# Passes without an inner loop, transposes side by side, and the sums for the routing inside the last layer

## The chip, the cores and the metric

The kernel runs on one core of one Trainium2 chip. The metric is the device time in microseconds (us) of one execution. The engines are PE (TensorE; PEld is its weight load), DVE (VectorE), ACT (ScalarE), POOL (GpSimd) and SP, whose queue issues most DMAs.

## What is computed

There are 16 images of 1024 tokens and 128 channels. A conv stage (group norm and windowed attention) makes t from x. Four layers of local attention with a relative position bias, each followed by a feed-forward part with a depthwise conv, turn a normalised t into a. Then t + a is normalised to u, and each pair of images (2048 tokens) is sent through the two of eight experts that its mean token selects.

```python
t = x + conv_attention(group_norm(x))
a = layer_norm(t)
for i in range(4):                       # odd layers on rows rolled by 32
    h = ln1(a)
    q, k, v = h @ Wqkv[i]                # 8 heads of 32, windows of 64
    rel = rel_shift((q + rpb) @ (pos @ Wrel[i]).T)
    a = a + (softmax((q + rcb) @ k.T / sqrt(32) + rel) @ v) @ Wout[i]
    g = relu(dwconv3(ln2(a) @ W1[i]))
    a = a + g @ W2[i]
t2 = t + a
u = layer_norm(t2)
p = softmax(mean_over_tokens(u) @ Wr)    # a row per group of tokens, scaled by capacity
w, e = top_k(p, 2)
y = sum_k w[k] * (gelu(u @ W1[e[k]]) @ W2[e[k]])
out = t2 + gamma * layer_norm(y + u) + beta
```

The routing is done here per image. `t2` is the residual of the block around the experts.

## The kernel before

All work is in pairs of images: 2048 tokens are 16 tiles of 128 rows, in 4 blocks (NB) of 4 tiles (TPB). A layer is 8 passes, one pass a pair. A pass (`pair()`) has two parts that every engine walks in the same written order, with semaphores between engines.

The attention of a pass has 16 steps n (a head pair hp and a block b) and 3 more to drain. In a step PE issues, in the order of `pe_attention`: position matmuls of a later step (`pe_rel`, L535, placed by the table REL_AT, at most two groups a step), transposes of the position logits into PSUM (`pe_bias`, L571, step n+1), scores on top of them (`pe_scores`, L587), the second position group, transposes of the probabilities (`pe_probs`, L599, step n-2), and values (`pe_values`, L612, step n-3). DVE takes the maximum (L1111), subtracts it into S (L1115), and divides values by their sum (L1128). ACT copies position logits (L868) and probabilities (L899). Between these DVE does the statistics (n = 6 to 9) and the normalisation (n = 13 to 16) of the next pair. `pe_bias` of n+1 and `pe_probs` of n-2 both wait for s_taken, which DVE's subtraction raises.

Then comes a list of jobs, BETWEEN: T and P to V make the next pass's operands, O and A finish the attention, N to F are the feed-forward part (F is PE's L517 and DVE's add L1174 into xr), R is a position group of the next pass.

```python
def of_layer(l, *last):
    with eng.Fori(0, (pairs - 1) // 2) as b:
        for q in range(2):
            pair(l, l * pairs + b * 2 + q, BETWEEN)
```

Each engine has a loop over the first three layers. In a layer three turns of this inner loop make six passes, and two passes are written out behind it. The last layer is written the same way behind the layer loop. So every third and fifth pass of a layer starts behind a jump back.

SP loads the next pair's rows xs, the residual rows xr (L1562 for the experts), and stores the result of a pass in scratch rows `a_scr` (the rolled layers need 6 DMAs for it).

Behind the last layer comes the sums phase. For each pair SP loads a and t, DVE's `dve_u` adds them into t2 (L1211, 2048 columns), takes statistics (L1014, L1019) and normalises to u (L1025), POOL makes the reciprocal deviations (L1372, L1374), PE multiplies u by ones (L698), ACT copies the sums (L971). Then the routing (L703 to L1249) and the experts. For a pair PE transposes u (L725), and runs W1 (L740) and W2 (L751); DVE adds u to the result, takes statistics and normalises again (L1259 to L1274); POOL scales W2 by the routing weights (L1483, L1485), adds the bias to u (L1496) and beta to t2 (L1502). `dve_moe` begins with `dve_u` of the next pair, since u and t2 were not kept. SP loads a and t of pair b+2 once u is ready, then the weights of pair b+1 (L1667 to L1670), then stores (L1681).

## Time and profile before

| | us |
|---|---|
| median of 3 runs (lowest, highest) | 5063.73 (5054.89, 5065.64) |
| the profiled execution | 5025.48 |
| its span | 5023.1 |
| conv stage and start of the layers, to the first pass's end | 710.2 |
| four layers, to the last add of F | 4559.0 |
| sums and routing, to the first expert matmul | 4696.2 |

The mean granted TensorE clock over the span is 0.946. The profiled execution took 38 us less than the median of the three runs; the parts below it are in its own time. The rows of the profile are further down.

### The profile page before, as it was taken

How to read it: one execution, taken by the hardware profiler on the slowest of the kernel's cores; microseconds unless marked ns; L12 is line 12 of the kernel's file. 1: busy time of each engine (PE TensorE's matmuls, PEld its weight loads, DVE VectorE, ACT ScalarE, POOL GpSimd, SP SyncE). 2: the span in 40 equal slices, each digit the busy share in tenths (PEclk: the TensorE clock that was granted, in tenths of full speed). 3: DMA queues.
4: the chain of work that ended last, by engine and by line, in shares of the span. 5: the costliest groups of instructions: out<-in, count | busy, mean ns of one | idle time of the engine just before them, and what ended most of it. 6: DMA issues, size and time to landing. Idle time of an engine off the chain costs nothing.

```text
span 5023.1 us, 170328 instructions
## 1 busy us (share of the span) xinstructions
PE 4466.3 (89%) x69572; PEld 3515.5 (70%) x69572; DVE 3810.3 (76%) x9225; ACT 2139.9 (43%) x3774; POOL 985.8 (20%) x1285
## 2 busy tenths in 40 slices
PE   7999699999988999999899999998899999995677
PEld 6777577777767777777777777776777777775555
DVE  6888777777777777777777777777777777767798
ACT  3333344444444444444444444444444444441232
POOL 4444111111111111111111111111111111103565
PEclk9999899999999999999989999999999999996788
DMA  2222211111111111111111111111111111114442
GB/s 64 67 67 71 58 45 45 45 45 45 45 51 48 45 45 45 45 45 45 51 48 45 45 45 45 45 45 51 48 45 45 45 45 45 45 41 123 124 107 72
DMA packets 401622, 271.82 MB, mean 54 GB/s; under 512 B 20125, under 2 KB 382869, under 8 KB 400885
## 3 DMA queue, kind: packets, MB, share of 16 engines
q1 hardware_dynamic: 380405, 194.26, 14.4%
q10 hardware_dynamic: 20480, 67.13, 5.7%
q8 instruction: 537, 8.80, 0.7%
q14 instruction: 200, 1.64, 0.1%
HBM read 133.40 MB, written 60.82 MB: 39 GB/s over the span
## 4 chain that ended last, share of the span: by engine, by line
PE 59%; DVE 16%; issue 10%; ACT 10%; DMA 2%; POOL 1%; SPq 1%; ACTq 1%; DVEq 0%; POOLq 0%
PE ps L535 12%; PE ps L612 7%; PE ps L587 7%; PE ps L599 6%; PE ps L571 5%; PE ps L485 5%; PE ps L517 4%; DVE Vd L1069 3%; ACT qf L831 3%; PE ps L551 3%; PE ps L459 2%; PE ps L430 2%; ACT kT L841 2%; PE ps L408 1%; PE ps L463 1%
## 5 line engine op out<-in xcount | busy, mean ns | idle before, releaser
L1111 DVE TENSOR_REDUCE mx<-ps 128x8 f32<-128x512 f32 x640 | 438.8, 686 | 467.7 <-PE ps L587 418.9
L535 PE MATMUL ps<-QA,RA 128*128 128x32 bf16 x8192 | 678.6, 178 | 80.6 <-ACT kT L841 28.8
L1372 POOL TENSOR_SCALAR rstd<-mv 128x4 f32<-128x4 f32 x384 | 99.5, 259 | 3251.3 <-DVE mv L1019 3115.9
L535 PEld LDWEIGHTS ps<-QA,RA 128*128 128x128 bf16 x8192 | 628.9, 96 | 119.2 <-issue 37.7
L899 ACT ACTIVATE PT<-ps 128x512 f32<-128x512 f32 x640 | 381.6, 596 | 744.9 <-PE ps L599 744.9
L535 PE MATMUL ps<-QA,RB 128*128 128x32 bf16 x8192 | 672.5, 177 | 14.2 <-issue 14.1
L535 PE MATMUL ps<-QC,RC 128*128 128x32 bf16 x8192 | 672.4, 177 | 4.1 <-issue 4.1
L535 PEld LDWEIGHTS ps<-QC,RC 128*128 128x128 bf16 x8192 | 629.0, 96 | 15.0 <-issue 15.0
L535 PEld LDWEIGHTS ps<-QA,RB 128*128 128x128 bf16 x8192 | 631.4, 97 | 6.9 <-issue 5.9
L1115 DVE TENSOR_TENSOR S<-ps,mx 128x512 f32<-128x512 f32 x640 | 442.7, 692 | 21.9
L612 PE MATMUL ps<-Vd,PT 128*64 128x66 f32 (+1 forms) x10240 | 445.0, 230 | 11.9 <-issue 5.9
L612 PEld LDWEIGHTS ps<-Vd,PT 128*64 128x64 f32 x10240 | 357.4, 139 | 120.7 <-issue 109.5
L599 PE MATMUL ps<-ident,S 128*128 128x128 f32 x2560 | 423.4, 289 | 8.7 <-DVE S L1115 8.7
L1374 POOL TENSOR_TENSOR rstd<-rstd,power 128x4 f32<-128x4 f32 x384 | 399.4, 1040 | 32.2 <-POOL rstd L1372 0.3
L587 PE MATMUL ps<-kT,qf 32*64 32x64 f32 x16384 | 393.8, 228 | 6.9 <-issue 6.9
L430 PE MATMUL ps<-xT,w_att 128*128 128x512 f32 x576 | 315.2, 630 | 86.5 <-DVE Vd L1069 58.1
L587 PEld LDWEIGHTS ps<-kT,qf 32*64 32x64 f32 x16384 | 315.6, 137 | 105.0 <-issue 104.9
L868 ACT ACTIVATE xT<-ps 128x512 f32<-128x512 f32 x256 | 153.0, 598 | 518.4 <-PE ps L535 518.4
L868 ACT ACTIVATE relT<-ps 128x512 f32<-128x512 f32 x256 | 152.4, 595 | 442.9 <-PE ps L535 442.9
L447 PE MATMUL ps<-w_att,xT 128*128 128x256 f32 (+1 forms) x1280 | 292.0, 368 | 41.5 <-DVE Vd L1069 24.4
L599 PEld LDWEIGHTS ps<-ident,S 128*128 128x128 f32 x2560 | 277.0, 143 | 57.7 <-issue 17.6
L447 PEld LDWEIGHTS ps<-w_att,xT 128*128 128x128 f32 x1280 | 217.0, 191 | 136.9 <-ACT Vd L847 52.9
(177 smaller groups left out, 9402.1 us busy)
## 6 DMA issues: line engine op xcount, KB each, us to landing
xs<-a_scr SPq DMA_DIRECT2D x80, 512.0 KB, 6.6
xr<-a_scr SPq DMA_DIRECT2D x80, 512.0 KB, 6.7
a_scr<-xr SPq DMA_DIRECT2D x64, 512.0 KB, 3.3
QC<-QA ACTq DMA_DIRECT2D x64, 256.0 KB, 3.7
QA<-QA ACTq DMA_DIRECT2D x64, 256.0 KB, 3.6
QC<-kE ACTq DMA_DIRECT2D x64, 256.0 KB, 3.6
QA<-kE ACTq DMA_DIRECT2D x64, 256.0 KB, 4.4
Vd<-t_scr SPq DMA_DIRECT2D x32, 512.0 KB, 7.0
```

Source lines behind the costliest of these rows:

```text
L430: nc.tensor.matmul(ps[2 * (k % 2)][:, :], wqc if lt is None else wq[c], xT[:, blk(b)], start=True, stop=True).then_inc(q_ready.sem, 1)
L447: last = nc.tensor.matmul(ps[k % 4][:, j * cols:(j + 1) * cols], xT[:, n * P:(n + 1) * P], w, start=True, stop=True, skip_group_check=True)
L485: last = nc.tensor.matmul(ps[6 + k % 2][:, j * P:(j + 1) * P], oT[:, c, n * P:(n + 1) * P], w[c], start=False, stop=c == len(w) - 1, skip_ ...
L535: last = nc.tensor.matmul(dst, r[:, hp, 2 * (WIN - 1 - t):2 * (2 * WIN - 1 - t)], q[:, hp // 2, hp % 2, t, :], start=i == 0, stop=i == 2, ...
L587: ins = nc.tensor.matmul(ps[1 + m % 3][WIN * w2:WIN * (w2 + 1), j * P + WIN * h:j * P + WIN * (h + 1)], qf[r, c, w * WIN:(w + 1) * WIN], k ...
L599: last = nc.tensor.transpose(ps[4 + n % 2][:, j * P:(j + 1) * P], S[:, n % 3, j * P:(j + 1) * P], ident[:])
L612: last = nc.tensor.matmul(ps[6 + n % 2][WIN * w2:WIN * (w2 + 1), j * P:j * P + cols], PT[:, n % 2, j * P + WIN * w2:j * P + WIN * (w2 + 1) ...
L868: nc.scalar.activation(relT[hp % 2][:, :, tb * TB:(tb + 1) * TB], ps[0][:, :].rearrange("p (t w) -> p w t", w=NW), ACT.Copy)\
L899: nc.scalar.activation(PT[:, m % 2, :], ps[4 + m % 2][:, :], ACT.Exp).then_inc(pt_taken.sem, 1)
L1111: own.made(nc.vector.tensor_reduce(mx[:, n % 2, :], bank, AX_X, ALU.max))
L1115: nc.vector.tensor_tensor(S[:, n % 3, :].rearrange("p (a s) -> p a s", s=WIN), bank, mx[:, n % 2, :].unsqueeze(2).to_broadcast([P, 8, WIN] ...
L1374: nc.gpsimd.tensor_tensor(part, part, power[:, 0:TPB], ALU.pow).then_inc(done.sem, 1)
```

## The change

1. The inner loop over passes is gone: the loop over three layers holds 8 passes, and the last layer's 8 passes are written out behind it.
2. In a step, `pe_probs` is moved ahead of `pe_scores` and of the second position group, right behind `pe_bias`. The position group R4 leaves step 0 and becomes the last job of BETWEEN; R5 takes step 0, and R6 has step 1 alone.
3. t is stored with 32 rows more per image, so that rolled rows can be read (two more small stores per conv pass). In the last layer each pass loads the t rows into the buffer of xn and adds them to xr (job B, DVE). In the next pass's attention DVE takes statistics of it (n = 2 to 5) and normalises it in place (n = 7 to 10), POOL makes the reciprocal deviations, PE sums (step 12, 16 matmuls), and ACT copies the sums. SP stores t2 and u instead of a, 2 DMAs each, and loads the next xr only behind the sum. Pair 7's statistics and sum come behind the last pass.
4. The experts load u and t2. `dve_u` and POOL's reciprocals for it are gone. SP loads pair b+2 once pair b's result is ready, stores it un-rolled in 6 DMAs, and then issues the weights of b+2.

```diff
 BETWEEN = jobs("T0 O0 O1 T1 A0 O2 O3 T2 T3 A1 N0 A2 A3 Q0 Q1 X0 Q2 N1 Q3 X1 N2 N3 X2 P0 P1 V0 H0 P2 X3 V1 H1 "
-               "P3 H2 V2 V3 H3 P4 V4 V5 H4 V6 V7 H5 M0 M1 H6 H7 Y0 Q4 Q5 Y1 Q6 M2 Q7 M3 Y2 F0 R0 p0 F1 R1 "
-               "p1 Y3 R2 p2 F2 R3 F3")
+               "P3 H2 V2 V3 H3 P4 V4 V5 H4 V6 V7 H5 M0 M1 H6 H7 Y0 Q4 Q5 Y1 Q6 M2 Q7 M3 Y2 B0 B1 B2 B3 F0 R0 p0 F1 R1 "
+               "p1 Y3 R2 p2 F2 R3 F3 R4")
...
-REL_AT = {4: 0, 5: 1, 6: 1, 7: 2, 8: 4, 9: 5, 10: 6, 11: 6, 12: 8, 13: 9, 14: 10, 15: 10}
+REL_AT = {5: 0, 6: 1, 7: 2, 8: 4, 9: 5, 10: 6, 11: 6, 12: 8, 13: 9, 14: 10, 15: 10}
...
+USTATS_AT = 2
+UNORM_AT = 7
+USUM_AT = 12
...
+                if n == USUM_AT and p:
+                    pe.wait_ge(rel_taken.sem, rel_taken.at(lt, NSTEP))
+                    pe_usum(pe, p - 1)
                 if n < NSTEP and lt is None:
                     pe_conv_scores(pe, it, n)
                 if n < NSTEP and lt is not None:
                     if n + 1 < NSTEP:
                         pe_bias(pe, it, lt, n + 1)
-                    pe_scores(pe, it, lt, n)
-                for m in rels[1:]:
-                    pe_rel(pe, it, lt, m)
                 if 2 <= n < NSTEP + 2:
                     if n == 2 and lt is not None:
                         pe.wait_ge(xo_ready.sem, xo_ready.at(lt, 0))
                     pe_probs(pe, it, n - 2)
+                if n < NSTEP and lt is not None:
+                    pe_scores(pe, it, lt, n)
+                for m in rels[1:]:
+                    pe_rel(pe, it, lt, m)
...
-            def of_layer(l, *last):
-                with eng.Fori(0, (pairs - 1) // 2) as b:
-                    for q in range(2):
-                        pair(l, l * pairs + b * 2 + q, BETWEEN)
-                if pairs % 2 == 0:
-                    pair(l, l * pairs + pairs - 2, BETWEEN)
-                pair(l, l * pairs + pairs - 1, *last)
-
             with eng.Fori(0, layers - 1) as l:
-                of_layer(l, BETWEEN, l + 1)
-            of_layer(layers - 1, END)
+                for b in range(pairs - 1):
+                    pair(l, l * pairs + b, BETWEEN)
+                pair(l, l * pairs + pairs - 1, BETWEEN, l + 1)
+            l = layers - 1
+            for p in range(pairs):
+                pair(l, l * pairs + p, BETWEEN if p < pairs - 1 else END, None, p)
...
+        def pe_usum(pe, p):
+
+            pe.wait_ge(u_ready.sem, u_ready.at(p, NB))
+            for i in range(2):
+                for n in range(8):
+                    last = nc.tensor.matmul(ps[0][:, 2 * i:2 * i + 2], xr[:, 8 * i + n, :], ones[:, 0:2],
+                                            start=n == 0, stop=n == 7, skip_group_check=True)
+                last.then_inc(usum_ready.sem, 1)
...
+        def act_usum(act, p):
+
+            act.wait_ge(usum_ready.sem, usum_ready.at(p, 2))
+            for i in range(2):
+                nc.scalar.activation(usum[:, p * 2 + i:p * 2 + i + 1], ps[0][:, 2 * i:2 * i + 1], ACT.Copy, scale=1.0 / TOK)\
+                    .then_inc(usum_taken.sem, 1)
...
+                            if p is not None and (job, k) == ("R", 0):
+                                act.wait_ge(tt_added.sem, tt_added.at(p, NB))
...
+        def dve_ustats(dve, own, p, b):
+
+            if b == 0:
+                dve.wait_ge(xo_ready.sem, xo_ready.at((layers - 1) * pairs + p, NB))
+            for n in range(TPB):
+                last = nc.vector.bn_stats(stats[:, b * TPB + n, :], xr[:, b * TPB + n, :])
+            own.made(last)
+            own.wait()
+            for n in range(TPB):
+                last = nc.vector.bn_aggr(umv[:, b * TPB + n, :], stats[:, b * TPB + n, :])
+            last.then_inc(m_stats.sem, 1)
+
+        def dve_unorm(dve, p, b):
+
+            dve.wait_ge(m_rstd.sem, m_rstd.at(p, b + 1))
+            if b == 0:
+                dve.wait_ge(stored_2, p * 32 + 32)
+            for n in range(b * TPB, (b + 1) * TPB):
+                last = nc.vector.tensor_scalar(xr[:, n, :], xr[:, n, :], umv[:, n, 0:1], urstd[:, n:n + 1],
+                                               ALU.subtract, ALU.mult)
+            last.then_inc(u_ready.sem, 1)
 
...
+                if p and USTATS_AT <= n < USTATS_AT + NB:
+                    dve_ustats(dve, own, p - 1, n - USTATS_AT)
+                if p and UNORM_AT <= n < UNORM_AT + NB:
+                    dve_unorm(dve, p - 1, n - UNORM_AT)
...
+            if job == "B" and p is not None:
+                if k == 0:
+                    dve.wait_ge(tt_in.sem, tt_in.at(p, 32))
+                part = tt[:, k * TPB:(k + 1) * TPB, :].rearrange("p n c -> p (n c)")
+                nc.vector.tensor_tensor(xb, xb, part, ALU.add).then_inc(tt_added.sem, 1)
...
-        def dve_u(dve, own, n, j, q):
-
-            dve.wait_ge(m_in[q].sem, m_in[q].at(j, 64))
-            own.made(nc.vector.tensor_tensor(t2[q], tm[q], xm[q][:, :, :], ALU.add))
-            own.wait()
-            for k in range(NB):
-                dve_stats(dve, own, t2[q], k, m_stats)
-            for k in range(NB):
-                dve_norm(dve, n, t2[q], un[q], k, m_rstd, u_ready)
...
-                dve_u(dve, own, pairs + b0 + 1, pairs // 2 + j + q, 1 - q)
...
+                def last_pass(p, par):
+                    lt = p + (layers - 1) * pairs
+                    if p < pairs - 1:
+                        sp.wait_ge(xn_ready.sem, xn_ready.at(lt, NB))
+                        sp_load(sp, a_scr, (p + 1) * (2 * ROWS) + par * SHIFT, ROWS)
+                    if p:
+                        sp.wait_ge(u_ready.sem, u_ready.at(p - 1, NB))
+                        store_xr(u_scr, p - 1, stored_u)
+                        sp.wait_ge(usum_ready.sem, usum_ready.at(p - 1, 2))
+                        sp.wait_ge(stored_u, p * 32)
+                    else:
+                        sp.wait_ge(stored_a, pairs * 32 + lt * 96)
+                    sp_load_xr(sp, a_scr, p * (2 * ROWS) + par * SHIFT, ROWS)
+                    if p < pairs - 1:
+                        sp.wait_ge(xT_ready.sem, xT_ready.at(lt + pairs + 1, NB))
+                    else:
+                        sp.wait_ge(o_ready.sem, o_ready.at(lt + pairs, NSTEP))
+                        load_moe(0, 0)
+                    for i in range(2):
+                        sp.dma_start(tt[:, i * 8:(i + 1) * 8, :], tile_rows(t_scr, p * (2 * TROWS) + i * TROWS + par * SHIFT))\
+                            .then_inc(tt_in.sem, 16)
+                    sp.wait_ge(xo_ready.sem, xo_ready.at(lt, NB))
+                    store_xr(t2_scr, p, stored_2)
+
+                for l in range(layers - 1):
                     par = l % 2
...
+                sp.wait_ge(u_ready.sem, u_ready.at(pairs - 1, NB))
+                store_xr(u_scr, pairs - 1, stored_u)
+                sp.wait_ge(usum_ready.sem, usum_ready.at(pairs - 1, 2))
+                sp.wait_ge(stored_2, pairs * 32)
+                sp.wait_ge(stored_u, pairs * 32)
...
+                load_moe(1, 1)
...
                 def experts(b0, j, q, following):
-                    if not last_pairs(j):
-                        sp.wait_ge(u_ready.sem, u_ready.at(pairs + b0, NB))
-                        apart(sp)
-                        load_moe(b0 + 2, q)
                     if following:
                         load_experts(b0 + 1, 1 - q)
                     sp.wait_ge(out_ready.sem, out_ready.at(b0, NB))
+                    apart(sp)
+                    if not last_pairs(j):
+                        load_moe(b0 + 2, q)
                     for i in range(2):
-                        sp.dma_start(tile_rows(out, b0 * PTOK + i * TOK), yo[q][:, i * 8:(i + 1) * 8, :])\
+                        first = b0 * PTOK + i * TOK
+                        n = 8 * i + 7
+                        sp.dma_start(out[bass.ds(first + SHIFT, 7 * P), :].rearrange("(n p) c -> p n c", p=P),
+                                     yo[q][:, 8 * i:n, :]).then_inc(yo_free[q].sem, 16)
+                        sp.dma_start(out[bass.ds(first + SHIFT + 7 * P, P - SHIFT), :], yo[q][0:P - SHIFT, n, :])\
                             .then_inc(yo_free[q].sem, 16)
+                        sp.dma_start(out[bass.ds(first, SHIFT), :], yo[q][P - SHIFT:P, n, :]).then_inc(yo_free[q].sem, 16)
```

On PE, a late attention step of a pass outside the loops; `ident` is the identity of a transpose, `S` the probabilities, `kT,qf` the scores' operands, `osb` the attention's result. Before:

```order
L565 REGISTER_ALU
L571 MATMUL ps<-ident,xT 128x64x2 x4
L587 MATMUL ps<-kT,qf 64x64 x16
L599 MATMUL ps<-ident,S 128x128 x4
L612 MATMUL ps<-Vd,PT 64x66 x8
L459 MATMUL ps<-ident,osb 128x128 x4
```

And now:

```order
L577 REGISTER_ALU
L583 MATMUL ps<-ident,xT 128x64x2 x4
L611 MATMUL ps<-ident,S 128x128 x4
L599 MATMUL ps<-kT,qf 64x64 x16
L624 MATMUL ps<-Vd,PT 64x66 x8
L471 MATMUL ps<-ident,osb 128x128 x4
```

The transposes of S stood between the scores and the values; they now follow the transposes of the position logits.

On DVE, in the last layer, one step that has the next pair's statistics (`xs`). Before:

```order
L1014 BN_STATS stats<-xs 128x6 x4
L1019 BN_AGGR mv<-stats 128x2 x4
L1111 TENSOR_REDUCE mx<-ps 128x8
L1115 TENSOR_TENSOR S<-ps,mx 128x512
L1126 RECIPROCAL rden<-ps 128x8
L1128 TENSOR_TENSOR osb<-ps,rden 128x4x64
```

And now, with the pair before it in `xr`:

```order
L1062 TENSOR_SCALAR xr<-xr,umv,urstd 128x128 x4
L1036 BN_STATS stats<-xs 128x6 x4
L1041 BN_AGGR mv<-stats 128x2 x4
L1155 TENSOR_REDUCE mx<-ps 128x8
L1159 TENSOR_TENSOR S<-ps,mx 128x512
L1170 RECIPROCAL rden<-ps 128x8
L1172 TENSOR_TENSOR osb<-ps,rden 128x4x64
```

Four normalisations of a block stand ahead of the statistics and of the next step's maximum.

On PE, the sums. Before, the loop's end behind the last layer (`osb` holds u there) and the routing's matmul:

```order
L698 MATMUL ps<-ones,osb 128x2 x8
L696 REGISTER_ALU
L698 MATMUL ps<-ones,osb 128x2 x8
L701 ISA
L692 REGISTER_ALU
L692 COMPARE_AND_BRANCH
L703 MATMUL ps<-wr,usum 16x8
```

And now, inside the last layer's attention from the second pass on:

```order
L599 MATMUL ps<-kT,qf 64x64 x16
L624 MATMUL ps<-Vd,PT 64x66 x8
L708 MATMUL ps<-ones,xr 128x2 x16
L583 MATMUL ps<-ident,xT 128x64x2 x4
L611 MATMUL ps<-ident,S 128x128 x4
L599 MATMUL ps<-kT,qf 64x64 x16
```

The sums of one pair stand between two steps, ahead of step 13's transposes in this engine's order.

## Rows read from the trace of the kernel before

**Rows 1.** The page, part 1: busy time, share of the span, instructions of each engine

```profile
PE 4466.3 (89%) x69572; PEld 3515.5 (70%) x69572; DVE 3810.3 (76%) x9225; ACT 2139.9 (43%) x3774; POOL 985.8 (20%) x1285
```

**Rows 2.** Windows over the 8 passes behind a loop's jump: their sum and mean

```profile
sum 1016.74, PE 934.75 PEld 741.52 DVE 739.57 ACT 455.15 POOL 127.79; mean PE 116.84 PEld 92.69 DVE 92.45 ACT 56.89 POOL 15.97
```

**Rows 3.** Windows over 12 straight passes, second, fourth, sixth of each layer: their sum

```profile
sum 1452.52, PE 1349.33 PEld 1064.33 DVE 1107.33 ACT 682.43 POOL 183.89; mean PE 112.44 PEld 88.69 DVE 92.28 ACT 56.87 POOL 15.32
```

**Rows 4.** Timeline, PE, first transposes behind a jump: start, busy, [idle before <-releaser]

```profile
1835.55 0.65 PE L571 MATMUL ps<-ident,relT 128*128 128x128 f32 x4 [1.71 <-issue]
```

**Rows 5.** Timeline, PE, one late attention step and the start of the next

```profile
2006.06 0.66 PE L571 MATMUL ps<-ident,xT 128*128 128x128 f32 x4
2006.64 0.69 PE L587 MATMUL ps<-kT,qf 32*64 32x64 f32 x32
2007.26 0.66 PE L599 MATMUL ps<-ident,S 128*128 128x128 f32 x4
2007.85 0.69 PE L612 MATMUL ps<-Vd,PT 128*64 128x66 f32 x16
2008.47 0.66 PE L459 MATMUL ps<-ident,osb 128*128 128x128 f32 x4
2008.96 0.60 PE L571 MATMUL ps<-ident,xT 128*128 128x128 f32 x4
2009.49 0.69 PE L587 MATMUL ps<-kT,qf 32*64 32x64 f32 x32
```

**Rows 6.** Groups, the position matmuls: busy, mean ns | idle before, releasers

```profile
L535 PE MATMUL ps<-QA,RA 128*128 128x32 bf16 x8192 | 678.6, 178 | 80.6 <-ACT kT L841 28.8 <-ACT relT L868 23.4 <-ACT xT L868 22.0
```

**Rows 7.** Timeline, DVE, one group of statistics and what follows it

```profile
1990.66 0.86 DVE L1014 BATCH_NORM_STATS2 stats<-xs 128x6 f32<-128x128 f32 x4
...
1991.96 0.66 DVE L1111 TENSOR_REDUCE mx<-ps 128x8 f32<-128x512 f32 x1
```

**Rows 8.** Timeline, ACT, one image's sum copied out behind its eight matmuls

```profile
4659.11 0.17 ACT L971 ACTIVATE usum<-ps 128x1 f32 x1 [3.24 <-PE ps L698]
```

**Rows 9.** Window in the sums: us, PE, PEld, DVE, ACT, POOL, PEclk, DMA, GB/s

```profile
4640.00:4660.00 20.00, 13.98 (x64) 13.80 (x64) 16.40 (x64) 0.68 (x4) 5.01 (x8) 0.50 0.50 126
```

**Rows 10.** Timeline, from the last pass's end to the first expert matmul

```profile
4558.30 0.69 DVE L1174 TENSOR_TENSOR xr<-ps,xr 128x512 f32<-128x512 f32 x1 [1.31 <-PE ps L517]
...
4585.26 4.16 DVE L1025 TENSOR_SCALAR osb<-Vd,mv,rstd 128x128 f32<-128x128 f32 x16
...
4673.79 0.21 PE L703 MATMUL ps<-wr,usum 128*16 128x8 f32 x2 [0.55 <-ACT usum L971]
...
4696.22 4.24 PE L740 MATMUL ps<-xT,QA 128*128 128x512 f32 x5 [0.62 <-DMA QC<-in_moe_b]
```

**Rows 11.** Timeline, PE, the second pair's experts

```profile
4726.18 1.91 PE L725 MATMUL ps<-ident,osb 128*128 128x128 f32 x16
4727.95 0.70 PE L740 MATMUL ps<-osb,QA 128*128 128x512 f32 x1
...
4756.08 0.60 PE L725 MATMUL ps<-ident,relT 128*128 128x128 f32 x4
```

**Rows 12.** Timeline, SP's queue: out stores, a pair's loads, the weights' issues

```profile
4744.75 1.05 SPq L1681 DMA_DIRECT2D out<-work  x2
4746.17 1.03 SPq L1562 DMA_DIRECT2D xr<-a_scr  x1
...
4754.03 0.90 SPq L1667 DMA_DIRECT2D QA<-in_moe_w  x1
...
4758.81 0.33 SPq L1670 DMA_DIRECT2D QC<-in_moe_b  x1
...
5017.56 1.00 SPq L1681 DMA_DIRECT2D out<-work  x2
```

**Rows 13.** Timeline, DVE and POOL: a pair's normalisation among the experts

```profile
4795.61 8.45 DVE L1025 TENSOR_SCALAR osb<-Vd,mv,rstd 128x128 f32<-128x128 f32 x16
4797.36 4.56 POOL L1502 TENSOR_TENSOR Vd<-Vd,row 128x2048 f32<-128x2048 f32 x1
```

214 lines of the change are left out of this document (101 added, 113 removed).

## The prediction

> **What bounds it now.** The busy shares come first: PE is busy 89% of the span and DVE 76% [rows 1]. The question is then which of them sets the pace where, so I cut the layers into windows, from one pass's last add to the next. Twelve straight passes, those with code of their own on both sides, take 1452.52 / 12 = 121.04 us each, of which PE works 112.4 and DVE 92.3 [rows 3]. The eight passes that begin behind a jump of the inner loop take 1016.74 / 8 = 127.09 [rows 2]; ACT and DVE work as long in them as in the others, PE shows 4.4 more. So in the 32 passes PE is the bound, with DVE idle 121.0 - 92.3 = 28.7 us a pass. Behind the last layer it is otherwise: from the last add's end (4558.99) to the first expert matmul (4696.22) pass 137.2 us [rows 10] in which PE has only the sums to do, and DVE and the loads set the pace. Among the experts both alternate.
>
> **The change, part by part.** The sum is made against the profiled execution (5025.48 us), which lies 38 below the median of the runs; the difference is then taken off the median.
>
> **Inner loop.** Eight passes lose their jump. The stall that the rows show right at the jump is 1.71 us [rows 4], 13.7 us for eight. The windows show more: (127.09 - 121.04) x 8 = 48 [rows 2, 3]. The excess goes with the jump in all eight windows, and PE's own busy time carries most of it, so it is not a wait on DVE or on a load that would stay. I take 48, with 14 as the lower bound. A pass that is now straight is priced as the twelve that are straight already. The layer loop's two jumps stay. The Trainium skill, "Runtime: NRT & Kernel Launch", section "Instruction fetch mechanics", says that a taken branch to a target that has not been fetched waits for that fetch, while straight code is fetched ahead. The 1.71 us agree; by the stall alone the part would be worth 14 us, by the windows 48.
>
> **Transposes side by side.** A block of four transposes between matmuls takes 2006.64 - 2006.06 = 0.58 us and 2007.85 - 2007.26 = 0.59, together 1.17. Two blocks side by side take 2009.49 - 2008.47 = 1.02 [rows 5]. A join saves 0.15. Steps 2 to 15 have one, 14 a pass: 14 x 32 x 0.15 = 67 us. What takes the transposes' place beside scores and values costs nothing more in my sum: the turn from scores to position matmuls is already there in the old steps. No wait is added, since the bias of n+1 waits for the same subtraction as the probabilities. Bounds: 0, if the saving is only moved to the new neighbours (scores directly ahead of values), and 67.
>
> **Position groups.** PE waits ahead of a group's first matmul 80.6 us in all for ACT's copies, in parts of 28.8, 23.4 and 22.0 [rows 6]. The last two, for the two buffers of position logits, are where two groups stand in one step. Step 1's pair is parted, and R4 goes to the end of BETWEEN, so that ACT copies it while DVE does the pass's last add. One of three such pairs goes, and the wait at the pass's start with R4; I take 22 us off, the smaller of the two parts; bounds 0 and 45. Because some steps are set by DVE (those with normalisation), part of what PE saves comes back as a wait for DVE; I take 15 of the 67 + 22 back. Sum of the two: -74.
>
> **Last layer.** PE gets 16 matmuls for a pair's sum. Eight take 3.24 + 0.17 = 3.41 us [rows 8], but at a granted clock of 0.50 [rows 9], the lower of its two levels; inside the attention the clock must be near full, as its mean over the span is 0.946. At the full clock 16 cost about 3.4 us, 7 times: +24. DVE gets 4 x 1.30 for statistics [rows 7], 4.16 for 16 normalisations [rows 10] and at most 4 x 0.69 for the added t (the price of the same add from PSUM [rows 10]), 12.1 us a pass, in 28.7 idle ones. The steps they are put in mostly have a position group, which is PE's time; only where they have none (n = 3 and 7) will PE wait, for which I take 4 us over the layer. Bounds: 0, and 5 us a pass if the idle time is in the wrong place, 35. ACT's two copies are 0.17 each; POOL's eight operations are beside 15 busy us of 121 [rows 3]. SP's loads: t is needed only at B0, tens of us behind its issue; xr is issued behind the sum at n = 12 and needed at A0, six steps and more later, 18 us at 3 a step [rows 5]. Stores fall from 6 DMAs to 4. In all +28.
>
> The waits that this adds are: DVE at n = 7 for t2's store, with step 8's maximum queued behind it and PE's next transposes behind that; PE at n = 12 for the last normalisation (n = 10), with step 13's transposes behind it; ACT ahead of R0 for the added t, with PE's next position groups behind it. Each is due two steps or more after what it waits for was issued, at least 6 us; the store has six steps, some 20. If the normalisations slip by two steps, PE stands for them at n = 12, which is in the 5 us.
>
> The extra stores of t in the conv passes go to SP beside other work; if that cover is gone they cost 1.4 for two, as the out stores do [rows 12], 8 x 1.4 = 11. I take 0.
>
> **The sums phase.** 137.2 us go. What is left of it is for pair 7 alone: statistics 5.2, normalisation 4.2, an allowance of 1 for POOL's link between them, sums 6.8 (two images at the half clock of [rows 8, 9]), and some 4 for SP's loads of the router's weights, which now stand behind the sum (half of what four loads take in [rows 12]), so the routing's first matmul at about +21; from there to W1 22.4, as before (4673.79 to 4696.22 [rows 10]). 43.5 are left: -94. Bounds -85 and -100.
>
> **Experts.** From W1's first matmul to the last store pass 5017.56 - 4696.22 = 321.3 us [rows 10, 12]. PE's own work for a pair is 28.1 (4727.95 to 4756.08) and 1.8 for transposing u (4726.18 to 4727.95) [rows 11], 29.9. What goes is `dve_u`: statistics 5.2, a normalisation of 8.45 [rows 13], and an add over 2048 columns (4 x 0.69), some 16 us of DVE per pair. After it DVE has about 8 us of adds and statistics (4 x (0.69 + 1.30)) and the last normalisation: 4.16 + 8 x 0.69 = 9.7 alone, and up to twice that beside POOL, as 8.45 against 4.16 shows [rows 13, 10]. That is below 29.9. The other ring goes over SP: result ready, four loads (7.9 from 4746.17 to 4754.03), six stores at 0.7 (4.3), eight weights' issues (5.1) [rows 12], together 17.3, then a pair on PE (28.1), then the last normalisation with 3 us ahead of it (13 to 22): 58 to 67 for two pairs, 29 to 34 a pair. I take 31.5. First pair 30 + 7 x 31.5 + 12 for the end = 262.5: -59. Six stores instead of two at the very end add 4 x 0.7: +3. Bounds: 30 a pair, -69; 36 a pair, -27. On the 8.45 us, the Trainium skill ("SBUF — State Buffer", section "SBUF: two separate sides") says that DVE and GpSimd take a shared pair of ports in turn, and that the loser stands still for the whole instruction. Row and rule agree; by the rule the last normalisation, which then lies beside POOL's work for the next pair, would take the full 20 us, and the pair 33 rather than 31.5.
>
> Sum: -48 - 74 + 28 - 94 - 59 + 3 = -244, so 4782 for an execution like the profiled one, and 5063.7 - 244 = **4820** at the median.
>
> **Rivals.**
>
> **Joining gains nothing.** PE's saving shown in one place [rows 5] may belong to what stands ahead of it, and the new pair scores and values may pay it back. Then the part is worth only the position groups' 22 less some: 4820 + 60 = 4880. Against it: the 0.15 is seen with the same kinds of neighbours. Chance 0.12.
>
> **The experts stay at 35 to 36 a pair**, as the ring over SP and the contended normalisation add up: 4820 + 7 x 4 = 4848. For it: the ring's upper end is 34 from rows. Chance 0.18.
>
> **DVE sets the last layer's pace**: 5 us a pass rather than 0.6: 4820 + 31 = 4851. For it: 12 us are put into steps of which some have DVE work longer than PE's. Against: 28.7 idle. Chance 0.1.
>
> **More than forecast**: windows, joins and position groups all at their best, -52 - 90 - 69 - 100: about 4770. Chance 0.1.
>
> **Slower: straight code doesn't arrive in time.** PE's code nearly doubles, and each pass of it is now met once or three times. Instructions already come by DMA, jumps or not. To undo 244 us each of the 32 passes would have to lose 7.6 us more to it. The twelve straight passes speak against: they have PE at 112.4 of 121.0. What would speak for it is idle time before PE with no releaser, spread over a pass. At 10 us a pass the result is 4820 + 320 = 5140. Chance 0.03.
>
> **How the numbers follow.** The forecast itself has 0.46, with 4790 to 4850 as its own range. The range of 4755 to 4890 takes in the other cases but the slower one. No change within 0.2% (about 10 us, what a measurement can tell here) would need a loss of some 240 us that no row points to: 0.01. Slower 0.03, faster 0.96.
>
> **What would show it.** The windows of passes 3 and 5 come down to the others'; a straight pass of layers 0 to 2 takes 118.5 to 119.5 instead of 121; the two transpose blocks of a step take 1.0 together; a last-layer pass takes 3 to 5 us more than one of layer 2; the last add of F to W1 takes 43 us, not 137; the expert stores come every 31 to 32 us instead of 39. It would be wrong if PE showed more idle time in the straight passes than before, if the joined blocks still took 1.17, or if W1 waited for weights for more than 2 us a pair.

## The result and the profile after

The changed kernel takes 4921.37 us at the median of 4 runs (4919.28 to 4932.14), the kernel before 5059.31 over 4 runs: ratio 0.974 (0.9705 to 0.9775). It is faster by 138 us, not by the 244 forecast, and 31 us above the range. The profiled execution took 4920.59 us, its span is 4918.8 us; against the profiled execution before (5025.48, a short one of its runs) that is 105 us. By stage, between the two profiled executions, in us:

| | before | changed | difference | forecast |
|---|---|---|---|---|
| four layers, from the first pass's end to the last add | 3848.8 | 3869.9 | +21 | -94 |
| from there to the first expert matmul | 137.2 | 43.5 | -94 | -94 |
| from there to the span's end | 326.9 | 294.5 | -32 | -56 |

So the gain lies behind the layers; the layers themselves took no less time. The profiled execution before had a granted clock of 0.946, the executions of that kernel that ran beside the experiments 0.931 to 0.942, so at the median some of its layers' time is longer than in this table.

The page of the changed kernel, part 1, as in [rows 1]. DVE has lost 126 us of work, PE 67.

```profile
PE 4399.6 (89%) x69572; PEld 3527.6 (72%) x69572; DVE 3684.5 (75%) x8857; ACT 2131.2 (43%) x3774; POOL 949.7 (19%) x1221
```

Windows as in [rows 2, 3], pass by pass from one last add to the next, of the changed kernel. First the six passes of the first three layers that stood behind the inner loop's jump, then twelve other passes of these layers (second, fourth, sixth and seventh), then passes 2 to 7 of the last layer: their sums and means.

```profile
sum 721.47, PE 670.78 PEld 539.68 DVE 554.37 ACT 340.40 POOL 95.19; mean PE 111.80 PEld 89.95 DVE 92.39 ACT 56.73 POOL 15.87
...
sum 1455.02, PE 1343.11 PEld 1084.14 DVE 1108.84 ACT 680.39 POOL 190.82; mean PE 111.93 PEld 90.34 DVE 92.40 ACT 56.70 POOL 15.90
...
sum 788.80, PE 718.42 PEld 587.28 DVE 618.59 ACT 341.62 POOL 127.69; mean PE 119.74 PEld 97.88 DVE 103.10 ACT 56.94 POOL 21.28
```

A pass behind a former jump takes 721.47 / 6 = 120.2 us, the others 121.3; the same eighteen passes took 126.8 and 121.4 before. (The 127.1 and 121.0 of [rows 2, 3] are means over other sets, with the last layer in them.) So the jump is gone, but the straight passes take as long as before. A last-layer pass takes 788.80 / 6 = 131.5, which is 10 above an ordinary pass where 4 were forecast. PE works 7.8 us more in it than in an ordinary one; the 16 sum matmuls should have made 3.4.

From the last pass's add to the first expert matmul (timeline, DVE and PE), as in [rows 10]:

```profile
4580.12 0.69 DVE L1229 TENSOR_TENSOR xr<-ps,xr 128x512 f32<-128x512 f32 x1 [1.31 <-PE ps L529]
...
4603.69 0.20 PE L715 MATMUL ps<-wr,usum 128*16 128x8 f32 x2 [6.18 <-DMA row<-in_moe_rows]
...
4624.34 7.89 PE L752 MATMUL ps<-xT,QA 128*128 128x512 f32 x12 [15.17 <-DMA QC<-in_moe_b]
```

4624.34 - 4580.81 = 43.5 us, as forecast in the sum; its two halves, to the routing's first matmul and from there to W1, are 22.9 and 20.7 where 21 and 22.4 were put. The experts' timeline, SP's queue and PE around the third pair:

```profile
4677.64 1.01 SPq L1603 DMA_DIRECT2D xs<-u_scr  x2
4682.51 1.57 SPq L1743 DMA_DIRECT2D out<-work  x1
...
4689.55 0.38 SPq L1728 DMA_DIRECT2D QA<-in_moe_w  x1
...
4687.74 3.44 PE L737 MATMUL ps<-ident,xs 128*128 128x128 f32 x16 [2.72 <-DMA Vd<-t_scr]
4697.00 3.78 PE L752 MATMUL ps<-xT,QA 128*128 128x512 f32 x4 [5.81 <-DMA QC<-in_moe_b]
```

SP starts at 4677.64, when the first pair's result is ready, with the third pair's loads, then the stores, and 12 us later the weights; PE's W1 of the third pair waits for them until 4697.00. Two pairs take 4697.00 - 4624.34 = 72.7 us, 36 a pair. This is the rival of the prediction, not its 31.5. Over all eight pairs the starts of W1 are 35.4 us apart.

### The profile page after: what moved, and what is told of

The parts are those of the page before. It is cut to its first block, busy times and chain, and to the rows that moved or that the text cites. A ratio compares the mean times of both kernels' runs of the same rounds, so it can differ in the third digit from the quotient of the medians.

```text
span 4918.8 us, 167454 instructions
## 1 busy us (share of the span) xinstructions
PE 4399.6 (89%) x69572; PEld 3527.6 (72%) x69572; DVE 3684.5 (75%) x8857; ACT 2131.2 (43%) x3774; POOL 949.7 (19%) x1221
## 4 chain that ended last, share of the span: by engine, by line
PE 56%; DVE 19%; ACT 10%; issue 9%; SPq 2%; DMA 1%; POOL 1%; ACTq 1%; DVEq 0%; POOLq 0%
PE ps L547 11%; PE ps L599 6%; PE ps L624 6%; PE ps L611 5%; PE ps L497 5%; PE ps L583 5%; PE ps L529 4%; DVE Vd L1113 4%; ACT qf L846 3%; PE ps L563 3%; ACT kT L856 2%; PE ps L442 2%; PE ps L752 2%; PE ps L471 2%; DVE QC L1136 1%
## 5 line engine op out<-in xcount | busy, mean ns | idle before, releaser
L1411 POOL TENSOR_SCALAR rstd<-mv 128x4 f32<-128x4 f32 x320 | 84.4, 264 | 2782.1 <-DVE mv L1041 2536.9
L611 PE MATMUL ps<-ident,S 128*128 128x128 f32 x2560 | 410.5, 285 | 9.6 <-DVE S L1159 9.6
L442 PE MATMUL ps<-xT,w_att 128*128 128x512 f32 x576 | 322.2, 643 | 79.5 <-DVE Vd L1113 46.9
L1413 POOL TENSOR_TENSOR rstd<-rstd,power 128x4 f32<-128x4 f32 x320 | 332.1, 1038 | 26.7 <-POOL rstd L1411 0.2
L611 PEld LDWEIGHTS ps<-ident,S 128*128 128x128 f32 x2560 | 311.2, 147 | 33.2 <-issue 20.2
```

Of the source, the lines that this page charges most:

```text
L442: nc.tensor.matmul(ps[2 * (k % 2)][:, :], wqc if lt is None else wq[c], xT[:, blk(b)], start=True, stop=True).then_inc(q_ready.sem, 1)
L611: last = nc.tensor.transpose(ps[4 + n % 2][:, j * P:(j + 1) * P], S[:, n % 3, j * P:(j + 1) * P], ident[:])
L1413: nc.gpsimd.tensor_tensor(part, part, power[:, 0:TPB], ALU.pow).then_inc(done.sem, 1)
```

## The experiments

The twelve kernels below are called e1 to e12, in the order of their sections. The ratios are to the kernel before, run on the same chip; the changed kernel's own is 0.974. A difference of 0.001 is 5 us, and an interval reaches some 0.002 to 0.004 to either side. A difference of two ratios carries both intervals, some 0.005 in all, so only differences of 20 to 25 us and more are clear of the measurement; smaller ones rest on the trace alone. The trace of a kernel is one execution: in the changed kernel and in e3, e7 and e9, whose first three layers are the same code, passes 2 to 7 of these layers take 120.9, 121.3, 121.5 and 121.9 us on average, so there a difference of 1 us a pass between two kernels is not clear either.

### Passes written out alone

The kernel before, with this in `all_pairs` and no other edit:

```diff
-                of_layer(l, BETWEEN, l + 1)
-            of_layer(layers - 1, END)
+                for b in range(pairs - 1):
+                    pair(l, l * pairs + b, BETWEEN)
+                pair(l, l * pairs + pairs - 1, BETWEEN, l + 1)
```

> The kernel before with its passes written out and nothing else. Theory A (the jump was paid by the passes behind it): the eight passes behind a jump come down from 127.1 to about 121 us, the other passes stay, and the time falls by 45 to 52 us, to about 5010. Theory B (straight code pays part of it back as waits of PE for instructions, spread over all passes): the passes behind a jump come down as well, but the other straight passes grow by 1 us or more, and the time falls by 10 to 25 us.

4996.22 us, ratio 0.9899 (0.9859 to 0.9938): 51 us faster by the ratio, 58 by the medians on its chip, 38 between the profiled executions. The windows of the six passes behind the former jump, and of the other twelve:

```profile
sum 734.90, PE 685.68 PEld 544.00 DVE 553.88 ACT 341.24 POOL 95.81; mean PE 114.28 PEld 90.67 DVE 92.31 ACT 56.87 POOL 15.97
...
sum 1463.74, PE 1366.73 PEld 1081.95 DVE 1107.95 ACT 682.54 POOL 190.29; mean PE 113.89 PEld 90.16 DVE 92.33 ACT 56.88 POOL 15.86
```

122.5 and 122.0 us, where the same passes took 126.8 and 121.4: the jumped passes come down to the others', so theory A holds in the time. The others stand 0.6 us higher, which one profile can't tell from nothing; theory B's part is not shown. What a jump cost beyond its 1.71 us of standing is to be seen in two neighbouring passes of the kernel before, a straight one and one behind a jump (windows; the third number from the end is the granted clock):

```profile
2721.22:2841.14 119.92, 111.97 (x1936) 88.03 (x1932) 92.19 (x209) 56.87 (x100) 15.26 (x20) 0.99 0.18 47
2841.14:2970.50 129.36, 119.26 (x1960) 94.93 (x1962) 92.47 (x209) 56.87 (x100) 15.99 (x20) 0.92 0.18 44
```

In the eight windows of [rows 2] the granted clock is 0.92 to 0.99, in the twelve of [rows 3] 0.96 to 1.00. So the 4.4 us that PE works more behind a jump go with the lower clock there.

### The old order in a step

The changed kernel, with `pe_scores` and the second position group put back ahead of `pe_probs`.

> The changed kernel with the old order in a step: scores and the second position group ahead of the probabilities' transposes. Theory A (a join saves 0.15 us wherever PE sets a step's pace, and nothing in the six or so steps where DVE does): about 1.6 us a pass come back, the time rises by 45 to 55 us over that of the changed kernel, to about 4970. Theory B (the join itself saves nothing, its saving returns between scores and values): the time stays within 10 us of 4921.

4965.79 us, ratio 0.9828 (0.9793 to 0.9863): 44 us slower than the changed kernel. Theory A in the time, a little under its bounds. In the changed kernel's trace the two blocks take 3356.56 - 3355.59 = 0.97 us, where they took 1.17 [rows 5]. A late step there (timeline, PE):

```profile
3355.59 0.60 PE L583 MATMUL ps<-ident,xT 128*128 128x128 f32 x4
3356.03 0.60 PE L611 MATMUL ps<-ident,S 128*128 128x128 f32 x4
3356.56 0.69 PE L599 MATMUL ps<-kT,qf 32*64 32x64 f32 x32
```

Steps 13 to 15 have a normalisation, and there DVE sets 2.92 us a step in both kernels. In steps 6 to 13 of the first three layers, at the full clock, the time from one maximum of DVE to the next shows what a join is worth there: steps 6, 10, 12 and 13 take 0.15 us less than in the old order and step 7 takes 0.39 less, but steps 8, 9 and 11 take 0.29, 0.05 and 0.16 more. That is 0.5 us a pass for eight joins, where 8 x 0.15 = 1.2 were forecast; part of the saving comes back, probably because the scores now stand later in the step. The clock makes a part of the 44 us too. The fourth pass of the second layer in the changed kernel and in this one, and then the fifth in both (windows; the granted clock is the third number from the end):

```profile
1947.21:2066.95 119.74, 111.16 (x1951) 89.55 (x1948) 92.36 (x208) 56.70 (x100) 15.96 (x20) 0.99 0.18 47
1959.40:2082.99 123.59, 114.20 (x1951) 90.91 (x1948) 92.10 (x209) 56.80 (x100) 15.96 (x20) 0.97 0.18 45
...
2066.95:2186.81 119.86, 110.95 (x1951) 89.33 (x1948) 92.37 (x208) 56.70 (x100) 15.78 (x20) 0.99 0.18 47
2082.99:2201.37 118.38, 112.44 (x1951) 88.82 (x1948) 92.02 (x209) 56.80 (x100) 15.81 (x20) 0.99 0.18 47
```

Where the clock is 0.99 in both, PE works 1.5 us more in the old order, but the pass is not longer. It is longer where the clock is lower, which with the old order is the case in 15 of these 18 passes, in the changed kernel in 9. That the order changes the time is shown; that it does so by 0.15 us a join is not.

### One tile of eight in the sums

`for n in range(8)` becomes `range(7, 8)` in the sums of the first seven pairs; the routing rests on one tile an image.

> The changed kernel, in which the sums inside the last layer take one tile of each image instead of eight: 2 matmuls instead of 16 for each of 7 pairs; the routing of these images then rests on one tile. Statistics, normalisation, waits, loads and stores stay. Theory A (the burst of thin matmuls, and the lower clock behind it, cost 7 to 8 us a pass): the last layer's passes 2 to 7 come down from about 131 to 124 us, the granted clock stays near 1.0 behind the sums, and the time falls by 45 to 55 us, to about 4870. Theory B (DVE's added work sets these passes): they come down by less than 3.5 us, and the time falls by 10 to 24 us.

4879.94 us, ratio 0.9672 (0.9631 to 0.9713): 34 us faster than the changed kernel by the ratios, 41 by the medians, under theory A's 45 to 55 and above theory B's 24. The windows of last-layer passes 2 to 7:

```profile
sum 748.66, PE 679.68 PEld 551.30 DVE 617.91 ACT 341.90 POOL 126.78; mean PE 113.28 PEld 91.88 DVE 102.98 ACT 56.98 POOL 21.13
```

124.8 us instead of 131.5: 6.7 a pass, where theory A had 7 to 8. Theory A. Its mechanism shows in the changed kernel's windows around the sums of one pass (us, PE, PEld, DVE, ACT, POOL, granted clock, DMA, GB/s):

```profile
4128.00:4130.00 2.00, 1.89 (x17) 1.92 (x18) 1.80 (x4) 0.00 (x0) 0.00 (x0) 1.00 0.53 153
4130.00:4132.00 2.00, 2.00 (x16) 2.00 (x15) 0.00 (x0) 0.00 (x0) 0.00 (x0) 0.76 0.94 278
4132.00:4134.00 2.00, 2.00 (x11) 1.83 (x10) 0.00 (x0) 0.23 (x2) 0.00 (x0) 0.50 0.34 101
4134.00:4136.00 2.00, 2.00 (x48) 1.72 (x48) 0.65 (x1) 0.60 (x1) 0.00 (x0) 0.50 0.18 38
4136.00:4138.00 2.00, 2.00 (x16) 1.75 (x12) 1.27 (x4) 0.00 (x0) 0.00 (x0) 0.54 0.85 258
4138.00:4140.00 2.00, 2.00 (x56) 1.80 (x55) 1.16 (x2) 0.60 (x2) 0.00 (x0) 1.00 0.93 237
```

And the sums themselves, PE's timeline: 4.31 us and 1.18 of waiting for DVE's last normalisation.

```profile
4128.11 4.31 PE L708 MATMUL ps<-ones,xr 128*128 128x2 f32 x32 [1.18 <-DVE xr L1062]
```

The granted clock, 1.00 before, falls within the burst to 0.50, the lower of its two levels, and stays there for 6 to 7 us, most of them the next steps' ordinary work. So it is in all seven bursts of the last layer's passes, with a lower stretch of 7 to 14 us.

### The weights first

In SP's `experts`, the weights of pair b+2 once pair b's last matmuls are done:

```diff
-                    if following:
-                        load_experts(b0 + 1, 1 - q)
+                    if not last_pairs(j):
+                        sp.wait_ge(z_ready.sem, z_ready.at(b0, NB))
+                        sp.wait_ge(ub_ready.sem, ub_ready.at(b0, 2))
+                        apart(sp)
+                        load_experts(b0 + 2, q)
                     sp.wait_ge(out_ready.sem, out_ready.at(b0, NB))
...
                 load_experts(0, 0)
+                load_experts(1, 1)
```

> The changed kernel, in which the experts' weights of pair b+2 are issued once pair b's second matmuls are done, ahead of its loads and stores. Theory A (the ring over SP's queue, with the weights behind the loads and stores, sets 35.9 us a pair): W1 no longer waits 11 to 13 us at every second pair, a pair takes 30 to 32 us, and the time falls by 28 to 38 us, to about 4888. Theory B (the slowed last normalisation beside POOL sets it, the weights only seem to): W1 waits for the loads of u at the same place, and the time falls by less than 12 us.

4891.41 us, ratio 0.9689 (0.9654 to 0.9723): 26 us faster than the changed kernel by the ratios, 30 by the medians, just clear of the measurement. Theory A. SP's queue and PE's transposes for the third pair:

```profile
4645.90 0.34 SPq L1728 DMA_DIRECT2D QA<-in_moe_w  x1
...
4667.36 2.35 SPq L1603 DMA_DIRECT2D xs<-u_scr  x2
...
4677.34 3.44 PE L737 MATMUL ps<-ident,xs 128*128 128x128 f32 x16 [2.61 <-DMA Vd<-t_scr]
```

The weights are under way 21 us ahead of the loads, and W1 follows its transposes without a wait. The seven starts of W1 after the first are 31.8 us apart on average, 35.4 in the changed kernel. What is left is the 2.6 us for the loads behind the result.

### R4 back in step 0

The changed kernel with `REL_AT = {4: 0, 5: 1, 6: 1, ...` and no R4 at the end of BETWEEN.

> The changed kernel with position group R4 back in step 0 and R5, R6 together in step 1, and no R4 at the end of BETWEEN. Theory A (R4 lay under DVE's work of the first steps for nothing, and at the end of BETWEEN it delays the next pass's first scores by 1.2 us): DVE's idle time ahead of a pass's first maximum goes from 4.0 back to 2.8 us, and the time falls by 30 to 42 us, to about 4885. Theory B (as predicted: the pair R5, R6 in one step makes PE wait 0.69 us for a buffer, on the path): the time rises by 5 to 22 us.

4935.56 us, ratio 0.9763 (0.9725 to 0.9801): 12 us slower by the ratios, 14 by the medians, not clear of the measurement. Theory A falls. Its observation was right: the idle time of DVE ahead of a pass's first maximum is 4.01 us in the changed kernel (timeline, DVE),

```profile
3312.66 0.69 DVE L1155 TENSOR_REDUCE mx<-ps 128x8 f32<-128x512 f32 x1 [4.01 <-PE ps L599]
```

and 2.77 with R4 back, as before. But what is saved there comes back in steps 2 to 5, whose maxima take 15.1 us in all instead of 13.2 in the first three layers, with R4 to R6 among PE's work. R4 costs about the same in either place; its move is worth at most the 22 us forecast.

Together with e1 (the passes written out alone) and e2 (the old order) this makes four kernels that differ by the order in a step and by R4's place in the first three layers. Their passes 2 to 7 there, on average, in us:

| | R4 in step 0 | R4 at the end of BETWEEN |
|---|---|---|
| old order | 122.1 (e1) | 122.7 (e2) |
| transposes side by side | 121.4 (this run) | 120.9 (changed kernel) |

So the joins are worth 0.8 us a pass with R4 in its old place and 1.8 with R4 moved, and both edits together 1.2 instead of the 2.3 that -74 over 32 passes makes; a difference of 1 us is at the edge of what these traces tell.

### The sums in four groups

`pe_usum` cut into blocks of four matmuls, behind step 11's values and between the parts of step 12.

> The changed kernel with the 16 sum matmuls of a pair in four groups of four, one behind step 11's values, and in step 12 one each behind the transposes, the scores and the values. Theory A (the lower clock follows from the closed burst of thin matmuls): the granted clock stays near 1.0 in and behind step 12, a last-layer pass takes about 126 to 127 us instead of 131, and the time falls by 25 to 35 us, to about 4890. Theory B (16 thin matmuls lower the clock wherever they stand): the clock still falls to 0.5 behind step 12, and the time falls by less than 12 us.

4911.13 us, ratio 0.9716 (0.9674 to 0.9758): 12 us faster by the ratios, not clear; its last-layer passes take 129.0 us, 2.5 less. Theory B: in its trace the granted clock falls to 0.50 at all seven bursts, in six of them before the last group is through, and stays there for 3 to 10 us. Apart or close, the 16 matmuls lower it.

### Few tiles in DVE's added work too

On top of e3, statistics and normalisation of one tile in four inside the last layer.

> The changed kernel with one tile of eight in the sums, as in e3_few_sums, and also one tile of four in each block of DVE's added statistics and normalisation inside the last layer; the rest of u stays as t2, so the routing and the experts get other numbers. Theory A (DVE's added work costs 2 to 3 us a pass where two additions meet in steps 6 to 9): a last-layer pass goes from 124.8 in e3_few_sums to 122 us, and the time falls by 12 to 20 us below e3_few_sums, to about 4863. Theory B (what is left above an ordinary pass is waiting for instructions or loads): it stays within 1 us a pass, and the time within 8 us of e3_few_sums.

4875.84 us, ratio 0.9653 (0.961 to 0.9696), 10 us below e3 by the ratios, 4 by the medians: not clear. The windows of last-layer passes 2 to 7:

```profile
sum 736.01, PE 677.52 PEld 548.90 DVE 582.72 ACT 341.96 POOL 126.85; mean PE 112.92 PEld 91.48 DVE 97.12 ACT 56.99 POOL 21.14
```

122.7 us against 124.8: 2.1 a pass. In e3 DVE takes 4.2 us in each of three steps in which the pair's normalisation and the next pair's statistics meet, here 3.4. That is theory A by the windows; the time can't tell.

### Three edits together

R4 back, four groups, weights first, in one kernel.

> The changed kernel with three of the edits together: R4 back in step 0, the sums in four groups, the experts' weights ahead of the loads and stores. If the three places are apart from each other, the savings add up: 4921 - 30 (weights, measured) - 36 - 30 (both expected) = 4825, with 4810 to 4850. If R4's move and the groups bring nothing, 4891, as with the weights alone.

4895.13 us, ratio 0.9687 (0.965 to 0.9725), the same as with the weights alone. R4's return takes back what the groups give, if both are worth what they were alone; neither is clear of the measurement.

### The sums' operands turned round

```diff
-                    last = nc.tensor.matmul(ps[0][:, 2 * i:2 * i + 2], xr[:, 8 * i + n, :], ones[:, 0:2],
+                    last = nc.tensor.matmul(ps[0][32 * (p // 2):32 * (p // 2) + IMGS, i * P:(i + 1) * P], ones[:, 0:IMGS],
+                                            xr[:, 8 * i + n, :], start=n == 0, stop=n == 7, skip_group_check=True)
```

> The changed kernel with the operands of the sums turned round: ones is the resting operand, and a tile of u streams past it with its 128 columns, 16 matmuls a pair as before; the sums come out as rows, which are turned into columns once, ahead of the routing (16 small matmuls more, about 4 us). Theory A (the low column count of the sum matmuls lowers the clock, and their 0.24 us each is what a weight load per tile costs): the granted clock stays near 1.0 behind the sums, a group takes about 16 x 0.145 = 2.3 us instead of 3.8, a last-layer pass about 126 us instead of 131, and the time falls by 28 to 38 us. Theory B (the clock falls because PE waits 1.2 us for the last normalisation ahead of the sums, whatever the matmuls are): it still falls to 0.5, and the time falls by 5 to 12 us.

4895.68 us, ratio 0.9701 (0.9684 to 0.9718): 20 us faster by the ratios, 26 by the medians, at the edge of what is clear and below both of theory A's bounds. The windows around one pass's sums:

```profile
3878.00:3880.00 2.00, 1.55 (x15) 1.41 (x16) 1.93 (x6) 0.00 (x0) 0.00 (x0) 1.00 0.34 107
3880.00:3882.00 2.00, 2.00 (x20) 1.62 (x17) 0.20 (x1) 0.00 (x0) 0.00 (x0) 1.00 0.95 283
3882.00:3884.00 2.00, 2.00 (x51) 1.74 (x52) 0.20 (x1) 1.02 (x3) 0.00 (x0) 1.00 0.48 143
```

The clock stays at 1.00, here and at the six other bursts, with the same number of matmuls and much the same waits ahead of them: 1.2 to 1.5 us at six bursts, none at the seventh, in both kernels. The changed kernel's burst without a wait ahead lowers the clock too. So on the clock theory A holds: what lowered it was the form of the matmuls, not the wait. The form differs in two things, the columns that stream (2 or 128) and the resting operand (a new tile of u for each matmul, or the 16 columns of ones); which of them counts is not separated. Theory A's price did not hold: 16 still take 3.65 us, not 2.3, and a last-layer pass 128.1 us, 3.3 less.

### Turned sums and the weights first

> The sums as in e9_wide_sums and the experts' weights as in e4_weights_first, the rest as changed. If both savings are apart from each other: 4921 - 30 - 33 = 4858, with 4848 to 4872. If the turned sums bring nothing, 4891.

4860.4 us, ratio 0.9634 (0.9618 to 0.9651), in the range for savings that add up.

### The loads later

In SP's passes, ahead of the load of xs (in the first three layers xr follows it):

```diff
+                        sp.wait_ge(o_ready.sem, o_ready.at(lt + pairs, 1))
                         sp_load(sp, a_scr, ...
```

> The changed kernel, in which SP issues a pass's loads of xs (and in the first three layers of xr behind them) only when step 3's values are done, some 14 us into the pass, not together with the store of the pass before. Theory A (PE's waits for no visible releaser, 49 us in the first three layers and 32 in the last, are waits for its instructions, which come late while stores, loads and ACT's copies fill the DMA engines; in the last layer the clock falls behind the longest of them): those waits shrink by half, a last-layer pass loses 3 us or more, and the time falls by 25 to 50 us, to about 4885. Theory B (straight code costs these waits whatever else moves): they stay within 10 us, and the time within 10 us of 4921.

4885.45 us, ratio 0.9687 (0.9664 to 0.9711): 27 us faster than the changed kernel by the ratios, 36 by the medians. Theory A on the time; of the waits it had half go, and it is some 40%, as follows. The loads of xs are issued some 12 us into a pass, 6 to 10 us later than in the changed kernel. PE's waits with no visible releaser (the view of waits: in all, times, longest), first in the kernel before, where L571 is a pass's start behind a jump:

```profile
PE ps L571 <- issue: 21.3, 10, 2.8
PE ps L535 <- issue: 20.4, 24, 2.3
PE ps L587 <- issue: 6.9, 11, 1.6
PE ps L612 <- issue: 5.9, 9, 1.3
PE ps L430 <- issue: 4.7, 2, 3.0
```

In the changed kernel:

```profile
PE ps L599 <- issue: 29.8, 20, 4.1
PE ps L547 <- issue: 28.2, 20, 3.0
PE ps L442 <- issue: 15.0, 8, 3.0
PE ps L583 <- issue: 9.9, 3, 4.0
PE ps L624 <- issue: 1.5, 2, 1.0
```

And with the later loads:

```profile
PE ps L547 <- issue: 18.6, 22, 1.7
PE ps L442 <- issue: 15.1, 8, 3.0
PE ps L599 <- issue: 13.3, 14, 1.9
PE ps L583 <- issue: 9.1, 3, 4.1
PE ps L624 <- issue: 3.9, 4, 1.0
```

Two kinds are to be set apart: L571 and L583, in which the starts behind jumps lie, and L430 and L442, which in the last layer make 1.7 us a pass some 100 us into it. The other waits grow from 33.2 to 59.5 us with the change, and the later loads take them to 35.8. They lie 7 to 22 us into a pass, where position groups are dense and stores, loads and ACT's copies fill the DMA engines. With the passes written out alone (e1) they are 17.8 + 9.0 + 1.1 = 27.9 us, so straight code by itself does not bring them; with R4 back (e5) they are 41.9, so R4's new place brings a part, and the rest is open. The longest one, in a last-layer pass of the changed kernel, in PE's timeline and then in windows:

```profile
4094.04 0.26 PE L599 MATMUL ps<-kT,qf 32*64 32x64 f32 x1 [4.06 <-issue]
```

```profile
4080.85:4088.85 8.00, 8.00 (x257) 7.29 (x254) 4.03 (x4) 2.17 (x4) 0.00 (x0) 1.00 0.86 222
4088.85:4096.85 8.00, 3.94 (x73) 3.12 (x75) 5.74 (x14) 1.42 (x3) 1.27 (x2) 0.79 0.58 111
4096.85:4104.85 8.00, 8.00 (x223) 7.29 (x217) 6.16 (x24) 2.16 (x4) 1.27 (x2) 0.78 0.01 3
```

PE stands 4.06 us, and the clock is then at its lower level for part of these and of the next 8 us, so such a wait is paid more than once. With the later loads a last-layer pass takes 127.9 us instead of 131.5. What PE waits for can be read from the DMA queues. In the time of this wait (the view of DMA, 4089.98 to 4094.04; packets, MB, share of 16 engines):

```profile
q8 instruction: 1, 0.02, 2.1%
```

This packet, one of 525 in the span and 16 KB long, starts at 4091.32 and ends at 4092.67, 1.37 us before PE goes on. It is so throughout: of the 45 waits in the changed kernel's list other than L442's, 44 end 1.2 to 1.8 us behind the end of a packet of the instruction queue (one 2.8), in the kernel before all 54 end 1.3 to 2.1 us behind one. L442's seven in the last layer have none within 10 us. So these waits are for instructions, as far as two records side by side show it; no run changed the way of the instructions alone.

### All three that helped

Later loads, turned sums, weights first.

> The late loads together with the turned sums and the early weights of e10_wide_weights. If the late loads help: 4860 - 35 = 4825, with 4810 to 4840. If they do nothing, 4860.

4834.83 us (4827.65 to 4841.06), ratio 0.9579 (0.9557 to 0.9601), within its range: the fastest kernel of the study, 87 us below the changed one at the median, 211 below the kernel before on its chip. Here the clock does fall at two of the seven turned bursts, the two with the longest waits ahead of them (1.8 and 2.0 us; at most 1.5 at the others).

## Why the prediction was wrong

The sign was right and the places were, but the gain was too large by 106 us at the median, by 139 between the profiled executions: 115 in the layers, 24 in the experts.

**Last layer**, +28: this is the step that failed most. A last-layer pass takes 131.5 us against 121.3, which makes some 71 over seven passes. The sum matmuls were priced at the full clock "inside the attention", though the only rows for them [rows 8, 9] had the lower one; I took the clock for a matter of the place, and it followed from the matmuls. Their own 3.4 us a pass were right (3.65 without a fall of the clock in e9); what was left out is the lower clock behind them, 3.3 more. With few of them a pass takes 6.7 us less, so they cost 47 us instead of 24. DVE's added work costs at least 2.1 a pass, 15 us, where 4 in all were taken (e7 leaves a quarter of it in place); the bound of 35 held for it. The last 1.4 us a pass are open.

**Transposes side by side**, -67 less a part of 15: the price of the two blocks was right (0.97, forecast 1.02), the step from there to time was not. "What takes the transposes' place beside scores and values costs nothing more" fails in steps 8, 9 and 11, which got longer. The old order costs 44 us by its own run, in which the clock has a part; by the passes the joins are worth 0.8 to 1.8 us each, not 2.1.

**Position groups**, -22: about half at most. The cover was overlooked: R4, R5 and R6 lay beside DVE's work in the first steps, so the 0.69 us wait between R5 and R6 that went was mostly covered, and R4 moved to where PE is the bound. It also moved the first maximum of a pass 1.2 us back, and PE's waits for instructions (e11) are 18 us longer with it than without (e5).

**Inner loop**, -48: right in the time, 51 measured alone, and the whole excess of the windows over the straight passes went, not only the 1.71 us at the jump. Why the windows show more, the lower clock behind the jump, the prediction did not say.

**No term at all** was given to PE's waits without a releaser, which the rival of straight code named; that rival was weighed only at the price that would turn the sign. Jumps and L442 left out, they grew by 26 us, and the later loads take 24 of them back and 27 to 36 us of time. But the rival was right only in part: passes written out alone do not raise them. The Trainium skill, "Runtime: NRT & Kernel Launch", section "Instruction fetch mechanics", says that crossing from one block of straight code to the next is mostly hidden. Beside full DMA engines these waits, each behind a packet of instructions, were not hidden, and the measurement decides.

**The sums phase**, -94: right in the sum (43.5 left), with luck in its halves. PE waits 6.2 us for the router's rows where 4 were put for the loads, and from the routing to W1 it is 1.8 us shorter than before.

**Experts**, -59: the ring over SP was right and mis-sized in each of its terms. From the result to W1 pass 19.4 us, not 17.3; PE's pair takes 30.6, not 28.1 (4624.34 to 4654.95); from there to the result it is 22.7, where 13 to 22 were given, with 20.2 for the last normalisation beside POOL. Together 72.7 for two pairs, where 58 to 67 were given: 36 a pair, -32 with the end. The prediction named this rival with its price, and gave it 0.18.

These parts overlap and can't be added up to the 106. The later loads alone take 3.6 us off a last-layer pass, of which the sums and DVE leave only 1.4 unexplained; and the runs are told at the median, the windows in one execution.

Of the three signs that the prediction named for being wrong, two came. PE is idle 9.3 us in a straight pass of the first three layers, 8.6 before, and W1 waits 5.8 to 7.2 us for weights at every second pair. The joined blocks do take 1.0. The rivals were each priced alone; 28 for the experts, 31 for the last layer and 60 for the joins would make 4939 together, and all three came in part.

## What to carry to other kernels

A matmul's price goes with the clock of the stretch that it makes, not only of the stretch that it is put in: here a run of matmuls with two columns, each with a new resting tile, pulled the clock down for itself and for what came behind. A saving read off one engine's timeline is time only if nothing that the other engine needs has moved back by it. Work that lies under another engine's work is free where it is, so a wait seen there is not a saving. When a transfer is put ahead of others on one queue, look which of them the bound engine needs first: here W1 stood 6 to 7 us at every second pair for weights that were issued behind six stores. And shortfalls that are measured one at a time and add up to the missing sum do not prove the sum: they can overlap.

## What was not expected of the hardware

16 fp32 sum matmuls take 3.65 us with u as the streamed operand (128 columns), and 3.8 to 5.0 us with u as the resting one (2 columns), but only the second lowered the clock within the burst, at seven of seven against none, behind much the same waits. And PE lost up to 4.06 us at a time with no releaser, in code without a jump, while the DMA engines moved some 200 GB/s; PE went on 1.2 to 1.8 us after a packet of instructions had landed. Issuing 1 to 2 MB of loads 6 to 10 us later in each pass gave back 27 us.
